# Relative attention by units of four heads and 16 neighbouring rows per partition, with the score shift moved from a trip through DRAM to moves inside SBUF

### What is the reference?

```python
# 16 batches, S = 512 rows, D = 128, H = 16 heads of P = 8
def _relative_shift(x):
    b, h, s, _ = x.shape
    x = jnp.pad(x, ((0, 0), (0, 0), (0, 0), (1, 0)))
    x = x.reshape(b, h, s + 1, s)
    return x[:, :, 1:, :].reshape(b, h, s, s)
q = heads(x @ Wq + bq)
k = heads(x @ Wk + bk)
val = heads(x @ Wv + bv)
pos = _sinusoid_pos_emb(S, D) @ Wp + bp
pos = pos.reshape(S, H, P).transpose(1, 0, 2)
content_score = jnp.einsum('bhsp,bhtp->bhst', q + u, k)
pos_score = jnp.einsum('bhsp,htp->bhst', q + v, pos)
pos_score = _relative_shift(pos_score)
score = (content_score + pos_score) / jnp.sqrt(jnp.float32(P))
weights = jax.nn.softmax(score, axis=-1)
out = jnp.einsum('bhst,bhtp->bhsp', weights, val)
out = out.transpose(0, 2, 1, 3).reshape(B, S, D)
return out @ Wo + bo
```

### What does the change do?

A unit of work is now four heads and all 512 rows. Partition 32h+i holds rows 16i to 16i+15 of head h, one beside the other, and one row more behind them (`row_behind`), padded to 513 columns. The shift of such a run of 16 rows is a shift within one partition, by a distance that depends on i; so for each i one DMA moves four partitions (one of each head) from `padded` to `score`, 32 KB in each. GpSimd issues 26 of these per unit and SyncE 6. The DRAM scratch of the shift is gone. The buffer `x` is used as one of the two score buffers, so the outputs of a batch are stored to DRAM and loaded back by the projection, and the values go through DRAM from the phase before. Queries are laid out block-diagonally over 128 partitions, in separate copies for u and for the content, and position and content products contract over 128 partitions instead of 32. Value products come every second step, four heads side by side, with the moving rows taken in runs of 32 from four rows of `probs`. There are still 512 steps with two 128x512 tiles each. The diff, cut to its core:

```diff
+        values = [ph.sb(f"values{i}", [P, HEAD_GROUPS, TILES, GROUP, V_W]) for i in range(2)]
...
+                        sp.dma_start(values_of(scratch, b), values[par][:].rearrange("p g t h c -> p (g t h c)"))\
+                            .then_inc(stored_qk[par], 16)
...
-                    act.activation(qu[par][:].rearrange("d (r p) -> d r p", r=TILES),
-                                   q_ps[par][:].rearrange("d (p r) -> d r p", r=TILES),
+                    act.activation(qu[par][:].rearrange("d (r p) -> d r p", r=RUN),
+                                   q_ps[par][:].rearrange("d (p r) -> d r p", r=RUN),
...
-                    dve.tensor_tensor(rows_at(v_all, b), v_ps[par][:], bv[:], ALU.add).then_inc(v_done, 1)
+                    wait_apart(dve, stored_qk[par], STORES + (b - par) * (STORES // 2), ln.passed)
+                    for g in range(HEAD_GROUPS):
+                        last = dve.tensor_tensor(values[par][:, g, :, :, 0:HD], group_of(v_ps[par], g),
+                                                 group_of(bv, g), ALU.add)
+                    last.then_inc(v_done, 1)
...
+def head_queries(dram, b, h, half):
+
+    return bass.AP(tensor=dram.tensor, offset=b * (HEADS * PARTS * S) + h * (PARTS * S) + half * (S // 2),
+                   ap=[[S, PARTS], [SLOT, RUN // 2], [1, SLOT]])
...
+def relative_attention_phase(nc, x, ident, scratch, pieces_moved):
+
+
+    STEPS = HEAD_GROUPS * RUN // 2
+    UNIT = RUN // 2
+    U_EVENTS = UNIT + 1
     T_LAG, PV_LAG, BACK_LAG, OUT_LAG = 2, 3, 4, 5
-    UNIT = 2 * TILES
-    LOADS = 2 * GROUP
-    V_W = HD + 1
     ACT_COPIES = (3,)
+    PIECES = [4 * j + i for i in range(4) for j in range(8)]
+    SP_PIECES, POOL_PIECES = PIECES[:6], PIECES[6:]
+    QUERY_LOADS = KEY_LOADS = 16 * GROUP
...
-        queries = [ph.sb(f"queries{g}", [P, S], F32R) for g in range(HEAD_GROUPS)]
-        keys = [ph.sb(f"keys{g}", [P, S], F32R) for g in range(HEAD_GROUPS)]
+        u_queries = [ph.sb(f"u_queries{k}", [P, RUN // 2 * P], F32R) for k in range(2)]
+        s_queries = [ph.sb(f"s_queries{k}", [P, RUN // 2 * P], F32R) for k in range(2)]
+        keys = [ph.sb(f"keys{i}", [P, S], F32R) for i in range(2)]
         pos = ph.sb("pos", [P, HEAD_GROUPS, S], F32R)
-        values = [ph.sb(f"values{g}", [P, TILES, GROUP, V_W]) for g in range(HEAD_GROUPS)]
-        padded = [[ph.sb(f"padded{i}{c}", [P, TILES, PAD_W]) for c in range(2)] for i in range(2)]
-        score = [[ph.sb(f"score{i}{c}", [P, TILES, S]) for c in range(2)] for i in range(2)]
+        values = [ph.sb(f"values{i}", [P, TILES, GROUP, V_W]) for i in range(2)]
+        padded = [ph.sb(f"padded{i}", [P, RUN + 1, PAD_W]) for i in range(2)]
+        other_score = ph.sb("other_score", [P, RUN * S])
+        score = [x[:].rearrange("p (r e) -> p r e", r=RUN), other_score[:].rearrange("p (r e) -> p r e", r=RUN)]
+        score_runs = [x, other_score]
+        probs = ph.sb("probs", [P, RUN, S])
         neg_max = ph.sb("neg_max", [P, 8])
-        probsT = [[ph.sb(f"probsT{i}{c}", [P, S]) for c in range(2)] for i in range(2)]
         own = ph.sb("own", [P, S])
         inv_sum = ph.sb("inv_sum", [P, TILES, GROUP, 1])
+        out_rows = ph.sb("out_rows", [P, TILES, HEADS, HD])
...
+        def run_of(i, piece):
+
+            return score_runs[i][piece::SLOT, :]
+
+        def shifted_run_of(i, piece):
+
+            flat = padded[i][:].rearrange("p r e -> p (r e)")
+            return flat[piece::SLOT, S - RUN * piece:S - RUN * piece + RUN * S]
+
+        def wait_for_run(eng, b, g):
+
+            wait_apart(eng, u_copied, U_EVENTS * (b * HEAD_GROUPS + g) + U_EVENTS, passed)
+            if not (isinstance(b, int) and b * HEAD_GROUPS + g < 2):
+                wait_apart(eng, max_done, RUN * (b * HEAD_GROUPS + g - 1), passed)
+
+        def diagonal(queries, h):
+
+            return queries[h * SLOT:(h + 1) * SLOT, :].rearrange("k (r h i) -> k r h i", r=RUN // 2, h=GROUP)[:, :, h, :]
...
+                def move_pieces(b, g):
+                    wait_for_run(sp, b, g)
+                    for piece in SP_PIECES:
+                        sp.dma_start(run_of(g % 2, piece), shifted_run_of(g % 2, piece))\
+                            .then_inc(sp_pieces_moved[g % 2], 16)
...
-                def pair(b, m):
-                    Q = b * PAIRS + m
-                    if m % 2 == 0 and pair_after(b, m, 2 * LEAD):
-                        wait_from(sp, s_ready, Q * (2 * TILES))
-                        next_b, next_m = pair_after(b, m, 2 * LEAD)
-                        load_operands(next_b, next_m // 2)
-                    ahead = pair_after(b, m, LEAD)
-                    if ahead:
-                        store_unshifted(*ahead, 0)
-                    if pair_after(b, m, 1):
-                        wait_from(sp, t_ready, Q * (2 * TILES))
-                        load_shifted(*pair_after(b, m, 1), 1)
-                    if ahead:
-                        store_unshifted(*ahead, 1)
-                    if pair_after(b, m, 2):
-                        sp.wait_ge(t_ready, Q * (2 * TILES) + TILES)
-                        load_shifted(*pair_after(b, m, 2), 0)
-
-                for m in range(PAIRS):
-                    pair(0, m)
+                move_pieces(0, 0)
+                wait_apart(sp, u_ready, U_EVENTS + 5, passed)
+                load_queries(u_queries, u_queries_loaded, 0, 2, 0)
+
+                def unit(b, g):
+                    N = b * HEAD_GROUPS + g
+                    first = isinstance(b, int) and N == 0
+                    if unit_after(b, g, 1):
+                        move_pieces(*unit_after(b, g, 1))
+                    if unit_after(b, g, 2):
+                        wait_apart(sp, u_ready, U_EVENTS * (N + 2), passed)
+                        load_queries(u_queries, u_queries_loaded, *unit_after(b, g, 2), 1)
+                    if not first:
+                        wait_apart(sp, s_ready, RUN * N, passed)
+                    load_queries(s_queries, s_queries_loaded, b, g, 1)
+                    if unit_after(b, g, 1):
+                        load_keys(*unit_after(b, g, 1))
+                        if not first:
+                            wait_apart(sp, pv_ready, TILES * N, passed)
+                        load_values(*unit_after(b, g, 1))
+                    if g == 1 and has_previous(b):
+                        store_outputs(b - 1)
+                    if unit_after(b, g, 1):
+                        wait_apart(sp, s_ready, RUN * N + RUN // 2, passed)
+                        load_queries(s_queries, s_queries_loaded, *unit_after(b, g, 1), 0)
+                    if unit_after(b, g, 3):
+                        wait_apart(sp, u_ready, U_EVENTS * (N + 2) + 5, passed)
+                        load_queries(u_queries, u_queries_loaded, *unit_after(b, g, 3), 0)
...
+                def move_pieces(b, g):
+                    wait_for_run(pool, b, g)
+                    for piece in POOL_PIECES:
+                        pool.dma_start(run_of(g % 2, piece), shifted_run_of(g % 2, piece))\
+                            .then_inc(pieces_moved[g % 2], 16)
+
+                pool.wait_ge(padded_set, 1)
                 for g in range(HEAD_GROUPS):
-                    pool.memset(queries[g][:].bitcast(F32), 1.0)
-                    last = pool.memset(keys[g][:].bitcast(F32), 0.0)
-                last.then_inc(operands_set, 1)
-                for i in range(2):
-                    for c in range(2):
-                        last = pool.memset(padded[i][c][:, :, 0:1], 0.0)
-                last.then_inc(padded_set, 1)
-                for g in range(HEAD_GROUPS):
-                    pool.memset(values[g][:, :, :, HD:V_W], 1.0)
-
-                def spread_values(b, g):
-                    if has_previous(b):
-                        wait_apart(pool, pv_ready, (b - 1) * STEPS + (g + 1) * UNIT, passed)
-                    own_v = rows_at(v_all, b).rearrange("p (t h c) -> p t h c", t=TILES, h=HEADS)
-                    pool.tensor_copy(values[g][:, :, :, 0:HD],
-                                     own_v[:, :, g * GROUP:(g + 1) * GROUP, :]).then_inc(v_ready, 1)
-
-                for g in range(HEAD_GROUPS):
-                    spread_values(0, g)
+                    move_pieces(0, g)
                 with pool.Fori(1, B) as b:
                     for g in range(HEAD_GROUPS):
-                        spread_values(b, g)
+                        move_pieces(b, g)
...
+                def unshifted(b, g, z, c):
+                    M = b * HEAD_GROUPS + g
+                    if c == 0:
+                        if z % 4 == 0:
+                            pe.wait_ge(u_queries_loaded[z // 4], QUERY_LOADS * M + QUERY_LOADS)
+                        wait_from(pe, u_copied, U_EVENTS * M + (z if z < 2 else z + 1))
+                    row = (2 * z + c) % (RUN // 2)
+                    last = pe.matmul(u_ps[:, c * S:(c + 1) * S], u_queries[z // 4][:, row * P:(row + 1) * P],
...
```

(127 more changed lines are left out.)

167 lines of the change are left out of this document (70 added, 97 removed).

### Where does the old version spend its time?

One profiled execution on the slowest core, in us unless ns is written; L12 is line 12 of the kernel. 1 busy time (PEld: TensorE's weight loads), 2 busy tenths in 40 slices (PEclk: granted clock), 3 DMA queues, 4 the chain that ended last, 5 costly groups with the idle time before them and its releaser, 6 DMA issues. The chain is left out here.

```text
span 3930.0 us, 77515 instructions
## 1 busy us (share of the span) xinstructions
PE 3171.8 (81%) x22868; PEld 2349.1 (60%) x22868; DVE 2771.8 (71%) x8015; ACT 2172.9 (55%) x3162; POOL 905.7 (23%) x957
## 2 busy tenths in 40 slices
PE   7985569948999257988898888898888899568994
PEld 7872358846887134655565555565555566457883
DVE  7879978867777454775676666776666677477774
ACT  3431124426777126775676666776676676246773
POOL 2224421157466210000000000000000000375664
PEclk9996679958999577998889888998888899778997
DMA  9102000012477679999999999999999999212776
GB/s 390 63 15 87 0 12 0 0 42 68 153 245 220 200 227 309 326 305 274 322 293 302 293 280 299 327 318 295 294 301 301 305 313 293 68 44 84 244 245 223
DMA packets 261722, 823.44 MB, mean 210 GB/s; under 512 B 50416, under 2 KB 85248, under 8 KB 225152
## 3 DMA queue, kind: packets, MB, share of 16 engines
q1 hardware_dynamic: 243200, 781.48, 62.6%
q0 software_dynamic: 18176, 37.52, 2.7%
HBM read 434.02 MB, written 384.83 MB: 208 GB/s over the span
## 5 line engine op out<-in xcount | busy, mean ns | idle before, releaser
L1975 DVE CUSTOM_DVE_ANT_0 rel_score<-rel_s,rel_score 128x512 f32<-128x512 f32 x1024 | 702.5, 687 | 552.2 <-DMA rel_score<-shift_scratch 269.0
L1932 ACT ACTIVATE rel_score<-rel_score,rel_neg_max 128x512 f32<-128x512 f32 x1024 | 735.8, 724 | 328.7 <-DVE rel_neg_max L1975 325.8
L1925 ACT COPY rel_padded<-rel_u 128x1024 f32<-128x1024 f32 x512 | 516.5, 1009 | 285.7 <-PE rel_u L1847 283.2
L1983 DVE COPY rel_probsT<-rel_tps 128x512 f32<-128x512 f32 x896 | 616.6, 688 | 73.5 <-PE rel_tps L1866 72.3
L1866 PE MATMUL rel_tps<-all_ident,rel_score 128*128 128x128 f32 x4096 | 614.6, 297 | 42.7 <-issue 23.6
L1866 PEld LDWEIGHTS rel_tps<-all_ident,rel_score 128*128 128x128 f32 x4096 | 478.0, 150 | 225.8 <-issue 190.8
L1882 PE MATMUL rel_o<-rel_probsT,rel_values 128*9 128x128 f32 x8192 | 597.3, 293 | 0.0
L1856 PE MATMUL rel_s<-rel_keys,rel_queries 32*128 32x512 f32 x1024 | 371.6, 531 | 209.5 <-DVE rel_neg_max L1975 143.4
L1847 PE MATMUL rel_u<-rel_pos,rel_queries 32*128 32x512 f32 x1024 | 448.9, 495 | 40.8 <-DMA rel_keys<-k_scratch 24.0
L1882 PEld LDWEIGHTS rel_o<-rel_probsT,rel_values 128*9 128x9 f32 x8192 | 374.8, 96 | 157.6 <-issue 85.0
L1820 POOL COPY rel_values<-attv_v_all 128x128 f32 (+1 forms) x64 | 18.6, 293 | 1770.0 <-PE rel_o L1882 1770.0
(11 more groups left out here) (349 smaller groups left out, 5643.7 us busy)
## 6 DMA issues: line engine op xcount, KB each, us to landing
shift_scratch<-rel_padded SPq DMA_DIRECT2D x256, 1026.0 KB, 14.3
rel_score<-shift_scratch SPq DMA_DIRECT2D x512, 512.0 KB, 14.6
moe1a_w<-w_rows_scratch SPq DMA_DIRECT2D x78, 512.0 KB, 4.9
moe1b_w<-w_rows_scratch SPq DMA_DIRECT2D x78, 512.0 KB, 4.9
expert_rows_scratch<-moe0a_zeros SPq DMA_DIRECT2D x24, 1397.5 KB, 36.6
q_scratch<-qkv_q_parts SPq DMA_DIRECT2D x48, 256.0 KB, 2.9
k_scratch<-qkv_k_parts SPq DMA_DIRECT2D x48, 256.0 KB, 3.5
rel_queries<-q_scratch SPq DMA_DIRECT2D x256, 48.0 KB
```

The costliest lines, as they stand in the source:

```text
L1925: act.copy(padded[m % 2][c][:, 2 * half:2 * half + 2, 1:PAD_W], u_ps[:].rearrange("p (r e) -> p r e", r=2)).then_inc(u_copied, 1)
L1932: act.activation(rows, rows, ACT.Exp, bias=neg_max[:, s % 4 * 2 + c:s % 4 * 2 + c + 1], scale=-1.0).then_inc(p_done, 1)
L1975: dve.tensor_tensor_reduce(rows, s_ps[c][:], rows, 1.0, 3.0e38, ALU.add, ALU.min, accum_out=neg_max[:, s % 4 * 2 + c:s % 4 * 2 + c + 1])\
L1983: dve.tensor_copy(probsT[s % 2][c][:], t_ps[c][:]).then_inc(t_copied[c], 1)
```

### What were the times without the change?

| | |
|---|---|
| median of 3 runs | 3929.27 us (3927.41 to 3940.41) |
| the profiled execution | 3931.78 us, span 3930.0 us |
| mean granted TensorE clock | 0.868 |
| busy over the span | PE 81%, PEld 60%, DVE 71%, ACT 55%, POOL 23% |
| hardware DMA queue | 781.48 MB, 62.6% of 16 engines' span |

### What happened to the run time?

Change in run time: +31.9%.

The changed kernel takes 5181.75 us (median of 10 runs, 5167.33 to 5189.91) against 3928.34 us before (10 runs): a ratio of 1.319, with a 95% interval of 1.316 to 1.322. The profiled execution is 5179.11 us with a span of 5177.3 us, and the mean granted clock fell from 0.868 to 0.791. The forecast was 3760 us.

The account below looks back on a forecast made before the run. The move was to bound the attention: 64 units of 25 us, 1600 us, 230 less than now; against about 25 us of start and 35 us of DRAM, net 170 less, 3760 us, between 3600 and 4020.

Parts of the forecast that it names:

- the price of a unit: Attention, eight steps: 22 us of GpSimd issues plus 3 to land, about 25 us; 64 units make 1600 us.
- The limit moves from the DMA engines to compute and to the move: Attention: DMA engines limit before, 0.95 busy; shift traffic halves, compute remains per step, and the move is the new limit.
- the 1.6 us: Moves of the shift: time for a row of 32 KB at 20 GB/s an engine, used in the slower case.
- GpSimd's issues set the unit: Moves of a unit: GpSimd issues 26 pieces in a row, estimated 0.85 us each, 22 us, about 25 with landing.
- The landing: End of a unit's moves: 3 us for the pieces to land, added to 22 us of issues.
- SyncE's six pieces add nothing to a unit: Unit's moves: the sum of about 25 us holds only GpSimd's issues and landing, with no term for SyncE's pieces.
- at worst they gather with the query loads on a few engines: Attention, strongest slower case: SyncE's pieces and query loads share few DMA engines; unit 31 us, kernel 4100; slower had chance 0.25.
- Compute at 2.85 us a step: Attention: by compute alone a step could fall to about 2.85 us, a unit of eight steps to 23 us.
- The extra row of each run: Attention compute: once in eight steps it adds a product and half of a copy that takes 1009 ns.
- 170 were forecast: Whole kernel: net gain of 170 us, after 230 us less in the attention and the added costs outside it.
- The clock: TensorE in the attention: 3.03 us a step at a clock of 0.91, or 2.76 at full clock.
- Costs outside the attention, 60 us: Longer start, about 25 us, and outputs and values through DRAM with a load ahead of the projection, about 35 us.

### Why was the prediction wrong?

The forecast was 3760 us, faster; the kernel took 5181.75 us. A unit (four heads of a batch, eight steps) was to take 25 us and takes 47.9; 64 units at 23 us more are 1466 us, which is the miss of 1422 us and a little. **The main cause is that the loads of each unit's second half of queries stand in SyncE's queue behind six pieces of the next unit's shift (a piece is one DMA that moves four rows of 32 KB), and the queue gets through them late because GpSimd's 26 pieces are moved at the same time.** TensorE waits about 20 us for these loads in each of 63 units, 1268.7 us in all by the profile, about as much as the whole loss (the span grew by 1247 us). With the six pieces given to GpSimd and every byte kept, the kernel took 4036.69 us. With the six pieces kept in SyncE's queue and GpSimd's 26 left out, the loads were through SyncE's issue 16.6 us after the first piece instead of 29.4 us, and the kernel took 4092.97 us.

**The step that failed** is the price of a unit: the sum took it as GpSimd's 26 issues and 3 us of landing, and put SyncE's six pieces, with the query loads behind them, at nothing.

- *The limit moves from the DMA engines to compute and to the move.* Half right. The shift's traffic was halved and the DMA engines' busy share fell from 0.95 to 0.51, but the moves ran at a lower rate. Two rows of the DMA view, 2400 to 2600 us, the kernel before and the kernel after (packets, MB, share of 16 engines' time):

```profile
q1 hardware_dynamic: 14007, 60.95, 94.7%
```
```profile
q0 software_dynamic: 3444, 14.30, 33.0%
```

  60.95 MB in 94.7% of 16 engines' 200 us are 20.1 GB/s an engine; 14.30 MB in 33.0% are 13.5 GB/s. A row of 32 KB inside SBUF so takes 2.4 us on average, not the 1.6 us that the prediction worked out from the rate of the way through DRAM. This is no fixed cost: the packet records of single rows in this window run from 1.2 to 5.5 us. Where both queues are busy the records overlap, and the share then reads above 1, as in this slice of the kernel after (its last three numbers are clock, DMA share and GB/s):

```profile
3045.00:3047.50 2.50, 0.00 (x0) 0.00 (x0) 0.00 (x0) 0.00 (x0) 1.00 (x2) 0.74 1.29 199
```
- *GpSimd's issues set the unit: 26 at an estimated 0.85 us, 25 us with the landing.* This step failed. An issue takes 0.56 us, all 26 take 14.5 us, and GpSimd idles 33 us a unit. The landing, put at 3 us without a row for it, took 7.5 to 7.9 us in the median. The sum weighed the engine that issues most and not the queue with loads behind its pieces.
- *SyncE's six pieces add nothing to a unit; at worst they gather with the query loads on a few engines, a unit takes 31 us and the kernel 4100 us.* The danger was named, but as a pile on engines and not as a place in a queue, and its size was missed by 17 us a unit; the 31 us are worked out from no row. The transfers were priced side by side. In fact they lie in series with compute: pieces, then the queries for the position products, then the content queries (34.8 us from the first piece until the product can start), then four steps (13.6 us), and only then the next unit's pieces, which wait for the last padded rows that are copied in these four steps. The buffer for the second half of the content queries is part of this chain, since its load cannot be asked for before the unit in front has used it.
- *Neither part alone makes the loss.* Without any moves the kernel took 3714.69 us; with all 32 pieces from GpSimd 322 us more, on the same chip; with SyncE's six alone 378 us more, on another chip that runs the kernel before 72 us faster. The two sum to 700 us; the changed kernel, timed where the kernel before takes 3928.34 us, lies 1467 us above the run without moves. So about half of that exists only where both are there. That the rows of the two queues hold each other up fits the packet records: SyncE's rows of 32 KB last 2.07 us on average without GpSimd's pieces and 2.97 us with them. How the engines share their time between the queues is not shown.
- *Order or crowding?* Both. With both query loads issued before the six pieces the kernel took 4630.29 us, 551 us less; the other loads were then held up. With the six pieces issued as 24 single rows, each in 16 packets of 2 KB, it took 5189.37 us: this did not help, but it also cost engine time (SyncE's queue rose from 17.7% to 30.6% of 16 engines' time), so whether a pile of rows on a few engines adds to the delay stays open. What paces SyncE's issues stays open too: a piece took 1.9 us in the stretch shown, 2.2 us in the median and still 2.0 us without GpSimd's pieces, a load with little in flight 0.3 to 0.45 us. The Trainium skill ("DMA: Bandwidth & Descriptors", "Queues, rings and completion order") states that each DMA engine goes round its queues and switches only at packet boundaries. The slow-down of SyncE's queue by GpSimd's pieces agrees with it; cutting GpSimd's rows of 32 KB into runs of 2032 bytes, which by that rule should have helped (packets of 8 KB and more fell from 551 to 94 in 200 us), gave 5597.72 us, but that cut also lowered the rate to 9.9 GB/s an engine, so it tests nothing cleanly; the load wait grew from 20 to 27 us a unit.
- *Compute at 2.85 us a step.* Too low. Without moves and at a clock of 0.97 a step took 3.13 us. The extra row of each run, priced with its copy at about 0.1 us a step, cost 1.5 to 1.9 us a unit by a wait on the one buffer for position scores, and VectorE's copies waited 30.8 us in 200 on the transposes. So about 25 us a unit was what this layout took without any moves, and the 147 us by which that run beat the kernel before on its chip are about the most it could have brought; 170 were forecast.
- *The clock* was taken at full speed. In the gaps it falls: from 3047.5 to 3065 us, with TensorE idle, it was 0.50. The first step behind a gap is slow. Timeline slices of the kernel after, around the restart at 3016.92 us (the slice, its length, busy us of PE, PEld, DVE, ACT and POOL, then the granted clock, the DMA share and GB/s):

```profile
3015.00:3017.50 2.50, 0.58 (x1) 0.50 (x2) 0.00 (x0) 0.00 (x0) 0.00 (x0) 0.50 0.48 87
3017.50:3020.00 2.50, 2.50 (x10) 2.09 (x9) 0.81 (x3) 0.97 (x2) 0.00 (x0) 0.50 0.28 45
...
3022.50:3025.00 2.50, 2.50 (x14) 1.86 (x14) 1.61 (x4) 1.35 (x2) 0.00 (x0) 1.00 0.00 0
```

  TensorE had stood still for 21.5 us and restarts at 0.50, the 1.2 GHz level; the first step takes 5.5 us (3016.92 to 3022.41), later ones at 1.00 about 2.8 us. This adds some 2.7 us a unit, and is part of the 13.6 us above; 63 times that would be some 170 us of the loss (an estimate from this one restart).
- *Costs outside the attention, 60 us.* Right in kind and a little high: 23 us at the start and 22 us ahead of the projection.

### What carries over to other kernels?

Before work is shared out between two DMA queues, write down for each queue what stands behind each transfer and when that is needed; a bulky prefetch in front of a small load that is due soon can turn a side path into the main path. Price transfers that run together as one load on shared engines, and follow a single buffer's cycle (free, ask, land, use) in series with the compute that frees it. A low DMA share in a window does not mean that DMA is not the limit: 0.51 here went with a queue whose loads came late for every compute engine.

### What did the runs show of the hardware?

- An issue on GpSimd of a direct move of four rows took 560 ns, with 16 runs in each row 620 ns; an indirect one of the same kernel takes 1053 ns.
- Issues on SyncE took 0.3 to 0.45 us with little in flight, and 2.2 us in the median for a piece of four rows of 32 KB (2.0 us without GpSimd's pieces). SyncE stands in the issue meanwhile, and all its later loads wait behind it.
- GpSimd's moves inside SBUF ran at 13.5 GB/s an engine in runs of 32 KB and at 9.9 GB/s in runs of 2032 bytes, beside SyncE's transfers and by the time of their packets, against 20.1 GB/s for the store and load through DRAM in the kernel before.
- ScalarE's copy of the value sums takes 1085 ns in place of 568 since the change reads and writes it in a permuted order. The groups of 2400 to 2600 us (before) and 3000 to 3200 us (after):

```profile
L1945 ACT COPY rel_own<-rel_o 128x512 f32<-128x512 f32 x7 | 4.0, 568 | 0.0
```
```profile
L2015 ACT COPY rel_own<-rel_o 128x512 f32<-128x512 f32 x4 | 4.3, 1085 | 0.7 <-PE rel_o L1945 0.7
```
